# Eight more rounds of the last block sample-wise, their products added in halves by GpSimd

### Which function is being tuned?

```python
e = jnp.stack([tbl_f[ids[:, f]] for f in range(32)], axis=1)      # 1024 x 32 x 64
II, JJ = np.triu_indices(32, k=1)                                  # 496 pairs
z = jnp.sum(e, axis=-1)
outer = jnp.einsum('bpd,pde,bpe->bp', e[:, II], kernels, e[:, JJ])
h = jnp.concatenate([z, outer, dense_ctx], axis=1)                 # 1024 x 544
h = jnp.maximum(h @ W_top1 + b_top1, 0.0)
h = jnp.maximum(h @ W_top2 + b_top2, 0.0)
y = h @ W_top3
```

### Which lines change?

Rounds 3, 8, 11, 15, 18, 21, 25 and 28 of the last block become sample-wise too. Their TensorE and VectorE work is that of the other sample-wise rounds; the products go to four slots laid over the `x_nat` of block 2, which is no longer read. GpSimd adds them: for each super it adds the upper half of each group of 64 elements to the lower half, with 32, 16, 8, 4 and 2 elements, each waiting for the one before, and then writes two additions of 8 elements each into `z_nat`. These rounds have no selector matmuls. `nat_sums` now also waits for GpSimd's additions of its 16 rounds.

```diff
--- before.py
+++ after.py
@@ -52,6 +52,8 @@
 LAST_Z = Z_TILES - 1
 
 NAT_ROUNDS = [2, 6, 9, 13, 16, 20, 23, 26]
+
+POOL_ROUNDS = [3, 8, 11, 15, 18, 21, 25, 28]
 K_CHUNK = 8
 K_CHUNKS = UNITS // K_CHUNK
 TILES_A_CHUNK = 2 * K_CHUNK
@@ -83,7 +85,7 @@
     return SUPERS[A_ROUND * rnd] + SUPERS[A_ROUND * rnd + 1]
 
 
-for _rnd in NAT_ROUNDS:
+for _rnd in NAT_ROUNDS + POOL_ROUNDS:
     _units = round_units(_rnd)
     assert all(unit == (_units[0][0], _units[0][1] + k) for k, unit in enumerate(_units))
 
@@ -146,6 +148,11 @@
         b2_sb = sb("b2_sb", [PART, N2])
         w3_sb = sb("w3_sb", [PART, N2])
 
+
+        OLD_BLOCK, POOL_SLOTS = BLOCKS - 2, 4
+        prod_pool = x_nat[:, OLD_BLOCK % X_BLOCKS, :, :].rearrange("p c n -> p (c n)")\
+            .rearrange("p (s n) -> p s n", s=POOL_SLOTS)
+
         h1_sb = k_sb[:, 0:N1 * B].rearrange("p (n b) -> p n b", b=B)
         h2_sb = k_sb[:, N1 * B:(N1 + N2) * B].rearrange("p (n b) -> p n b", b=B)
         y_sb = k_sb[0:1, (N1 + N2) * B:(N1 + N2) * B + B]
@@ -168,6 +175,7 @@
         s_prod = sem("prod_ready")
         s_sum = sem("sum_rounds_done")
         s_nat = sem("nat_sums_done")
+        s_tree = sem("pool_additions_done")
         s_zps = sem("z_ps_complete")
         s_xsum = sem("embedding_sums_done")
         s_xsumt = sem("embedding_sums_transposed")
@@ -179,17 +187,21 @@
         s_out = sem("out_stored")
 
         GATHERED = 16 * 2 * CHUNKS
+        TREE = 5 + 2
         PAIRS = BLOCKS * NF
         ALL_S = BLOCKS * S
         ALL_GENS = BLOCKS * GENS
 
-        T_ROUNDS = [g for g in range(BLOCKS * ROUNDS) if g % ROUNDS not in NAT_ROUNDS]
+        BY_ACT = [g for g in range(BLOCKS * ROUNDS) if g % ROUNDS in NAT_ROUNDS]
+        BY_POOL = [(BLOCKS - 1) * ROUNDS + rnd for rnd in POOL_ROUNDS]
+        T_ROUNDS = [g for g in range(BLOCKS * ROUNDS) if g not in BY_ACT and g not in BY_POOL]
         BATCHES = []
         for gen in range(ALL_GENS):
             here = [g for g in T_ROUNDS if g // ROUNDS_A_Z == gen]
             BATCHES += [here[k:k + A_BATCH] for k in range(0, len(here), A_BATCH)]
-        T_SUPERS = [s for s in range(BLOCKS * S) if s // A_ROUND % ROUNDS not in NAT_ROUNDS]
-        NAT_SUPERS = [s for s in range(BLOCKS * S) if s // A_ROUND % ROUNDS in NAT_ROUNDS]
+        T_SUPERS = [s for s in range(BLOCKS * S) if s // A_ROUND in T_ROUNDS]
+        NAT_SUPERS = [s for s in range(BLOCKS * S) if s // A_ROUND in BY_ACT]
+        POOL_SUPERS = [s for s in range(BLOCKS * S) if s // A_ROUND in BY_POOL]
         ALL_INNER = [s for s in range(ALL_S) if SUPERS[s % S][0][1] is None]
 
         def pair_m(n):
@@ -354,6 +366,27 @@
                             x_nat[:, b % X_BLOCKS, c, D * f:D * f + D], None, tables[f],
                             bass.IndirectOffsetOnAxis(ap=ids_all[:, at:at + 1], axis=0),
                         ).then_inc(s_gather[slot], 16)
+            for q, s in enumerate(POOL_SUPERS):
+
+                rnd, c = s // A_ROUND, s % A_ROUND
+                gen, k = rnd // ROUNDS_A_Z, 2 * (rnd % ROUNDS_A_Z)
+                part = prod_pool[:, q % POOL_SLOTS, :].rearrange("p (n d) -> p n d", d=D)
+                pool.wait_ge(s_prod, s + 1)
+                half, done = D // 2, q * TREE
+                while half > 1:
+                    nc.gpsimd.tensor_tensor(part[:, :, 0:half], part[:, :, 0:half], part[:, :, half:2 * half],
+                                            ALU.add).then_inc(s_tree, 1)
+                    done += 1
+
+                    pool.wait_ge(s_tree, done)
+                    half //= 2
+
+                pool.wait_ge(s_zps, gen - 1)
+                sums = prod_pool[:, q % POOL_SLOTS, :].rearrange("p (r k j e d) -> p r k j e d", r=2, j=SUB, e=2, d=D)
+                rows = z_nat[:, gen % 2, c, :, :].rearrange("p j (k w) -> p k j w", w=ROWS)
+                for r in range(2):
+                    nc.gpsimd.tensor_tensor(rows[:, r::2, :, k:k + 2], sums[:, r, :, :, :, 0], sums[:, r, :, :, :, 1],
+                                            ALU.add).then_inc(s_tree, 1)
 
         @block.scalar
         def _(act):
@@ -446,15 +479,27 @@
                     continue
                 b, units = s // S, SUPERS[s % S]
                 dve.wait_ge(s_t, s + 1)
-                if s in NAT_SUPERS:
-                    q = NAT_SUPERS.index(s)
-                    if q >= NAT_SLOTS:
-
-                        dve.wait_ge(s_nat, q - NAT_SLOTS + 1)
+                if s in NAT_SUPERS + POOL_SUPERS:
+                    if s in NAT_SUPERS:
+                        q = NAT_SUPERS.index(s)
+                        slot = prod_nat[:, q % NAT_SLOTS, :]
+                        if q >= NAT_SLOTS:
+
+                            dve.wait_ge(s_nat, q - NAT_SLOTS + 1)
+                    else:
+                        q = POOL_SUPERS.index(s)
+                        slot = prod_pool[:, q % POOL_SLOTS, :]
+                        if q == 0:
+
+                            dve.wait_ge(s_xt, (OLD_BLOCK + 1) * NF)
+                            dve.wait_ge(s_xsum, (OLD_BLOCK + 1) * NF)
+                            dve.wait_ge(s_prod, (OLD_BLOCK + 1) * S)
+                        if q >= POOL_SLOTS:
+                            dve.wait_ge(s_tree, (q - POOL_SLOTS + 1) * TREE)
                     at = PART * round_units(s // A_ROUND % ROUNDS)[0][1]
                     view = lambda t: t.rearrange("p (r e) -> p r e", r=2)
                     xj = x_nat[:, b % X_BLOCKS, s % A_ROUND, at:at + HB].unsqueeze(1).broadcast_to([PART, 2, HB])
-                    nc.vector.tensor_tensor(view(prod_nat[:, q % NAT_SLOTS, :]), view(t_ps[:, s % T_SLOTS, :]), xj,
+                    nc.vector.tensor_tensor(view(slot), view(t_ps[:, s % T_SLOTS, :]), xj,
                                             ALU.mult).then_inc(s_prod, 1)
                     continue
                 q = T_SUPERS.index(s)
@@ -554,6 +599,9 @@
             def nat_sums(gen):
 
                 pe.wait_ge(s_nat, len([s for s in NAT_SUPERS if s // A_ROUND // ROUNDS_A_Z <= gen]))
+                by_pool = len([s for s in POOL_SUPERS if s // A_ROUND // ROUNDS_A_Z <= gen])
+                if by_pool > 0:
+                    pe.wait_ge(s_tree, by_pool * TREE)
                 for c in range(CHUNKS):
                     for j in range(SUB):
                         at = j * W + c * PART
```

### What did one profiled run look like?

How to read it: one execution, slowest core, us unless ns; L and a number is a source line. 1 busy time by engine, 2 the same in 40 slices (tenths; PEclk the granted TensorE clock), 3 DMA queues, 4 the chain that set the end, 5 groups by cost and what they waited for, 6 DMA issues and landing times.

```text
span 469.7 us, 9786 instructions
## 1 busy us (share of the span) xinstructions
PE 428.6 (91%) x2880; PEld 232.6 (50%) x2880; DVE 326.2 (69%) x333; ACT 332.7 (71%) x2600; POOL 242.7 (52%) x261
## 2 busy tenths in 40 slices
PE   0277999979999998989999999999999999999997
PEld 0144455545655545445654455555645555544432
DVE  2156888867878886878788788888887779730011
ACT  2228798899658997999389989994889699701101
POOL 6777777777777777777777777773000000000000
PEclk9999999998999999989999999999999999999999
DMA  4444444112223211111111111111000000000000
GB/s 161 118 117 147 131 124 123 27 26 50 50 58 87 49 29 28 29 26 27 29 27 27 29 26 30 28 28 17 1 2 1 1 2 1 1 2 0 0 0 0
DMA packets 12214, 19.52 MB, mean 42 GB/s; under 512 B 5089, under 2 KB 5217, under 8 KB 12162
## 3 DMA queue, kind: packets, MB, share of 16 engines
q0 software_dynamic: 8192, 8.40, 9.7%
q1 hardware_dynamic: 3682, 10.36, 6.9%
q10 hardware_dynamic: 288, 0.13, 0.2%
HBM read 18.88 MB, written 0.00 MB: 40 GB/s over the span
## 4 chain that ended last, share of the span: by engine, by line
PE 70%; ACT 10%; issue 7%; DVE 7%; POOL 5%; DMA 1%; DVEq 0%; ACTq 0%; POOLq 0%
PE t_ps L530 26%; PE z_ps L549 17%; PE t_ps L518 10%; ACT prod_nat L416 8%; POOL x_nat L353 5%; PE t_ps L602 4%; DVE prod L473 4%; PE t_ps L615 3%; PE xt_ps L499 3%; PE t_ps L532 2%; PE z_ps L560 2%; DVE prod_nat L457 2%; ACT x_junk L385 2%; PE xt_ps L602 2%; DVE x L444 1%
## 5 line engine op out<-in xcount | busy, mean ns | idle before, releaser
L353 POOL DMA_INDIRECT x_nat<-in_tbl,ids_all x256 | 242.2, 946 | 78.9 <-issue 75.3
L416 ACT ACTIVATE prod_nat<-prod_nat 128x64 f32<-128x64 f32 x1024 | 244.7, 240 | 15.0 <-DVE prod_nat L457 14.7
L473 DVE TENSOR_TENSOR prod<-t_ps,x 128x1024 f32<-128x1024 f32 x176 | 206.2, 1214 | 19.6 <-PE t_ps L532 17.3
L530 PE MATMUL t_ps<-x,k_sb 64*128 64x256 f32 x768 | 197.9, 396 | 12.1 <-DVE prod_nat L457 4.5
L416 ACT ACTIVATION_READ_ACCUMULATOR prod_nat<-prod_nat 128x1 f32 x1024 | 191.0, 187 | 0.0
L532 PE MATMUL t_ps<-x,k_sb 64*128 64x256 f32 x704 | 183.3, 397 | 0.0
L530 PEld LDWEIGHTS t_ps<-x,k_sb 64*128 64x128 f32 x768 | 138.3, 190 | 62.4 <-issue 47.6
L532 PEld LDWEIGHTS t_ps<-x,k_sb 64*128 64x128 f32 x704 | 125.9, 190 | 0.0
L457 DVE TENSOR_TENSOR prod_nat<-t_ps,x_nat 128x1024 f32<-128x1024 f32 x64 | 77.0, 1216 | 21.9 <-PE t_ps L518 14.0
L549 PE MATMUL z_ps<-prod,select 128*32 128x512 f32 x768 | 89.0, 596 | 0.0
L385 ACT ACTIVATE x_junk<-x_nat 128x64 f32<-128x64 f32 x256 | 61.4, 241 | 24.2 <-DMA x_nat<-in_tbl,ids_all 24.1
(11 more groups left out here) (41 smaller groups left out, 142.5 us busy)
## 6 DMA issues: line engine op xcount, KB each, us to landing
k_sb<-in_kmat SPq DMA_DIRECT2D x16, 512.0 KB, 3.4
x_nat<-in_tbl,ids_all POOLq DMA_INDIRECT x256, 2.5
w_sb<-in_w SPq DMA_DIRECT2D x4, 256.0 KB
w_sb<-in_w SPq DMA_DIRECT2D x1, 512.0 KB
w_sb<-in_w SPq DMA_DIRECT2D x2, 128.0 KB
z_sb<-in_dense_t SPq DMA_DIRECT2D x2, 64.0 KB
ids_all<-in_ids ACTq DMA_DIRECT2D x1, 96.0 KB, 4.0
ids_all<-in_ids ACTq DMA_DIRECT2D x1, 32.0 KB, 1.6
```

Of the source, the lines that this page charges most:

```text
L353: nc.gpsimd.indirect_dma_start(x_nat[:, b % X_BLOCKS, c, D * f:D * f + D], None, tables[f], bass.IndirectOffsetOnAxis(ap=ids_all[:, at:at ...
L416: last = nc.scalar.activation(part, part, COPY, accum_out=z_nat[:, gen % 2, c, k % SUB, row:row + 1])
L473: last = nc.vector.tensor_tensor(dst[:, :, at:at + n, :], src[:, :, at:at + n, :], xj, ALU.mult)
L530: nc.tensor.matmul(t_ps[:, s % T_SLOTS, j * W:j * W + W], k_sb[0:D, at], x2_of(b)[0:D, a, :], start=True, stop=True)
```

### How fast was the old version?

| what | before |
|---|---|
| time, median of 3 | 470.15 us (468.7 to 470.79) |
| the profiled execution's own time, its span | 471.75 us, 469.7 us |
| TensorE busy (span) | 428.6 us, 91% |
| TensorE busy, 350 to 410 us | 60.00 of 60 us |
| VectorE / ScalarE busy (span) | 69% / 71% |
| GpSimd busy (span) | 242.7 us, of it 242.2 in the 256 gathers, none after 330 us |
| granted TensorE clock | 0.993 of full speed |

### Faster or slower?

The edit hardly moved the run time (+0.46%).

The changed kernel takes 472.92 us (median of 12, 471.49 to 474.4) beside 470.86 us of the kernel before, measured anew on the same chip: ratio 1.0046, 95% interval 1.0026 to 1.0067. Timed once more in the experiments the ratio was 1.0065 (1.0042 to 1.0087). It is slower by about half a per cent, where 468.0 us was forecast.

A forecast was written before the change was run, and what follows sets the result against it. The prediction took TensorE's matmuls to set the pace in the last block. From 470.15 us it took 7.2 us for selector sums and added 5.1 us of TensorE standing still: 468.0 us, range 465.0 to 471.0.

The forecast's parts named there:

- Round 15's additions hold up the closing transposes: Close of the last block's first accumulation: transposes wait for GpSimd's two supers of 3.6 us, ending at 8.0 us.
- The strongest way to the slow side: GpSimd additions of 5.5 us a super: a 9 us stall, queued rounds delaying it further, about 473 us; slower had chance 0.11.
- TensorE stands still for 5.1 us, and nothing more comes of it: At the first accumulation's close in the last block, TensorE's wait for GpSimd adds about 5.1 us, the only cost counted.
- A super costs TensorE 1.13 us, and VectorE's lag nothing, so eight rounds of sums are worth 7.2 us: Last block: TensorE sets the pace; selector sums cost 0.90 us a round, PSUM slots absorb VectorE's lag; -7.2 us.
- ScalarE's work is the same, so it adds nothing: Last block: ScalarE's work was taken as unchanged, with no term in the sum.
- GpSimd's additions hide everywhere else: Last block's other changed rounds, three or more apart (8 us and more), mostly hide additions; second accumulation closes at no cost.

### Why was the prediction wrong?

The forecast was 468.0 us: 7.2 us of selector sums removed, 5.1 us of a TensorE wait added. It came out slower, 472.92 against 470.86 us. **The main cause is that TensorE, at the close of the last block's first accumulation, waits 5.7 us for GpSimd's additions and then works at half clock for 4.6 us.** With the closing transposes moved eight supers later, and every addition still done, the kernel took 463.72 us beside 469.49 us of the kernel before, 1.2% faster instead of half a per cent slower.

Counted from the selector sums ahead of the last block to the end, the traces give: before 143.8 us, the change without GpSimd's halving additions 140.3, the change 146.6, the change with the transposes moved 138.1. So the sum that happened is -3.5 (all but GpSimd) + 4.4 (the wait for GpSimd, 5.7, less the 1.3 that TensorE waits for ScalarE there even without it) + 2.0 (half clock) = +2.9, beside the +2.8 of the traces. Against the forecast's -2.1 that is 4.9 us too much: 3.7 from the sums, 2.0 from the clock, and -0.7 from the wait (4.4 beside 5.1).

- **Round 15's additions hold up the closing transposes.** Right, in place and mechanism. The forecast had 3.6 us of additions a super and 5.1 us of wait; measured were 3.7 and 5.7. The strongest way to the slow side had been put down as additions of 5.5 us a super, for about 473 us. The time came out near that, but in another way.
- **TensorE stands still for 5.1 us, and nothing more comes of it.** This step failed by leaving out what the wait brings. The granted clock fell to half while TensorE was idle, and stayed there for 4.6 us of the work behind. Six extra matmuls put into the wait kept the clock at 2.4 GHz: the transposes took 1.05 us instead of 2.05, and the kernel took 471.63 us beside 472.74, although the extra matmuls made the wait 0.9 us longer. So the half clock costs about 2.0 us. The Trainium skill says this in "TensorE: Matmul & The Clock Gate", Part 1: an array that has been idle runs at 1.2 GHz, a busy one at 2.4 GHz. The trace agrees, with granted clocks of 0.50 and 1.00 of full speed.
- **A super costs TensorE 1.13 us, and VectorE's lag nothing, so eight rounds of sums are worth 7.2 us.** This step failed too: it read a pace as a cost. The profile invites it, since it shows TensorE as busy for 60.00 of 60 us in the last block of the kernel before. The timeline of the changed kernel right behind the stall, with all PSUM slots free, shows a feature-wise super as four steps of 0.21 us:

```profile
377.08 0.38 PE L575 MATMUL t_ps<-x,k_sb 64*128 64x256 f32 x1
...
377.94 0.38 PE L575 MATMUL t_ps<-x,k_sb 64*128 64x256 f32 x1
```

A super is 0.86 us of TensorE. The 1.13 us are VectorE's, whose products overlap by a little: one takes 1.21 us, but six stood in 6.87 us before, which is (6.87 - 1.21) / 5 = 1.13 us from start to start.

```profile
355.29 6.87 DVE L473 TENSOR_TENSOR prod<-t_ps,x 128x1024 f32<-128x1024 f32 x6
```

For the whole block that makes, as an estimate, 64 x 0.86 + 24 x 0.90 = 76.6 us of TensorE before and 64 x 0.86 + 16 x 0.90 = 69.4 after, beside 64 x 1.13 = 72.3 of VectorE in both: the bound falls by about 4.3 us and not by 7.2, since VectorE takes over. The estimate leaves out the other work of both engines. What came back, GpSimd's part apart, were 3.5 us. Of the 3.7 lost, 1.3 are the new wait for ScalarE, if it shows in full; the other 2.4 I put down to VectorE's pace. That share was not measured by itself. Two traces speak for it. With the transposes moved, and so with no wait at the close, the change gave back 143.8 - 138.1 = 5.7 us, still 1.5 short of 7.2. With VectorE's product in those 16 supers halved as well, it gave back 143.8 - 136.4 = 7.4 us, while TensorE's work was the same.
- **ScalarE's work is the same, so it adds nothing.** True of the work, wrong for the wait: the close moved two supers and a round of sums forward, to where ScalarE is still reducing round 13. Without GpSimd's halving additions TensorE waited 1.31 us for ScalarE there.
- **GpSimd's additions hide everywhere else.** Right: VectorE's products kept 1.21 us beside GpSimd's additions, and the second accumulation closed without a wait.

The prediction's range ended at 471.0 us. With the half clock in the sum (-7.2 + 5.7 + 2.0 = +0.5) it would have been about no change, and with the measured worth of the sums it is the loss that was measured (-3.5 + 4.4 + 2.0, the wait for ScalarE being counted in the first term).

### What carries over to other kernels?

Taking the last round of an accumulation off an engine also moves the point where the accumulation closes; look at what is still under way there, on every engine, and move the close to where all of it has landed, which here turned a loss of half a per cent into a gain of 1.2%. Price a wait of TensorE of several microseconds with the half clock behind it: the wait of 5.7 us brought 2.0 us of it here, a wait of 1.31 us none. Before a line's spacing is taken as its cost, find a stretch in which its buffers are free, here right behind the batch of sums or the stall: if it runs faster there, another engine sets the pace.

### What did the runs show of the hardware?

- GpSimd's fp32 addition of two SBUF operands: 1274, 733 and 461 ns for 512, 256 and 128 elements per partition, so (1274 - 733) / 256 = 2.1 ns an element, and 202 ns for 8. The Trainium skill, "GPSIMD Engine Reference", section 3.1, has 4497 ns for an fp32 `tensor_tensor` addition of 2,048 elements. That is 2.2 ns each, as an estimate, and the trace agrees. Seven dependent ones, each waiting for its own predecessor, came to 3.7 us a super.
- VectorE's fp32 products of 1,024 elements, one operand from PSUM, show 1.21 us each and start every 1.13 us. They kept the 1.21 us beside GpSimd's additions.
- The granted clock fell during an idle stretch of 5.7 us and was whole again 4.6 us after work began, in both profiled executions of the changed kernel; with 5.4 us of extra matmuls in a stretch of the same kind it did not fall, nor did it in an idle stretch of 1.31 us.
